# The low one-hots of four edges from one compare of paired 16-bit operands, in a graph network kernel

**Profiler page.** How to read it: one execution, slowest core, us unless ns; L and a number is a source line. 1 busy time by engine, 2 the same in 40 slices (tenths; PEclk the granted TensorE clock), 3 DMA queues, 4 the chain that set the end, 5 groups by cost and what they waited for, 6 DMA issues and landing times.

```text
span 5596.2 us, 65119 instructions
## 1 busy us (share of the span) xinstructions
PE 4769.5 (85%) x21358; PEld 3516.3 (63%) x21358; DVE 2488.2 (44%) x7334; ACT 3700.2 (66%) x3174; POOL 4060.0 (73%) x4195
## 2 busy tenths in 40 slices
PE   5566666668887999999899999989999988999997
PEld 3333333336665777777677777767777767777775
DVE  7698989872332333333233333333333332333333
ACT  3566666655665777777577777667776756777774
POOL 2677777777775777777677777767777776777776
PEclk9888888889998999999999999999999999999998
DMA  5655555557768777778777777977777787777775
GB/s 188 232 191 189 195 183 196 193 184 217 210 210 268 226 226 225 230 225 263 238 219 225 224 217 228 283 216 216 226 221 222 227 275 226 211 215 217 212 217 152
DMA packets 830915, 1222.41 MB, mean 218 GB/s; under 512 B 88449, under 2 KB 656130, under 8 KB 823954
## 3 DMA queue, kind: packets, MB, share of 16 engines
q1 hardware_dynamic: 629888, 669.78, 39.1%
q0 software_dynamic: 200288, 546.90, 31.6%
q10 hardware_dynamic: 434, 1.81, 0.1%
HBM read 1031.88 MB, written 186.25 MB: 218 GB/s over the span
## 4 chain that ended last, share of the span: by engine, by line
POOL 63%; issue 21%; PE 9%; DMA 3%; DVE 2%; ACT 1%; POOLq 1%; SPq 0%; DVEq 0%; ACTq 0%
POOL messages L825 63%; PE four_ps L1779 4%; DMA messages<-table,src_stage 2%; PE agg_ps L1669 1%; PE four_ps L1614 1%; DMA raw<-adjacency 1%; DVE gate_r L1176 0%; PE r_ps L1685 0%; ACT room L978 0%; PE z_ps L1685 0%; PE r_ps L1689 0%; PE r_ps L1622 0%; PE agg_ps L1676 0%; POOLq L156 0%; PE z_ps L1689 0%
## 5 line engine op out<-in xcount | busy, mean ns | idle before, releaser
L825 POOL DMA_INDIRECT messages<-table,src_stage x4151 | 4026.3, 970 | 1452.7 <-issue 1252.0
L1003 ACT ACTIVATE counts<-raw 128x2048 fp32r<-128x2048 uint8 x1624 | 2634.7, 1687 | 506.6 <-PE four_ps L1779 308.5
L1779 PE MATMUL four_ps<-counts,parts 128*128 128x512 f32 x11368 | 2789.5, 402 | 74.5 <-ACT counts L1003 58.0
L1779 PEld LDWEIGHTS four_ps<-counts,parts 128*128 128x128 f32 x11368 | 2148.4, 190 | 621.7 <-issue 165.3
L1275 DVE TENSOR_TENSOR selection<-agg_ps,dst_stage 128x1024 fp32r<-128x1024 bf16 x522 | 635.1, 1217 | 2407.0 <-PE agg_ps L1676 2406.2
L1669 PE MATMUL agg_ps<-messages,selection 128*128 128x256 f32 x4151 | 706.9, 318 | 379.9 <-DMA messages<-table,src_stage 379.1
L978 ACT ACTIVATE room<-four_ps 128x784 uint8<-128x784 f32 x832 | 632.4, 821 | 378.0 <-PE four_ps L1740 376.4
L1669 PEld LDWEIGHTS agg_ps<-messages,selection 128*128 128x128 f32 x4151 | 601.6, 209 | 441.2 <-DMA messages<-table,src_stage 440.1
L1740 PE MATMUL four_ps<-room 128*128 128x392 bf16 x1664 | 448.3, 377 | 258.7 <-DVE room L1410 125.5
L1409 DVE TENSOR_SCALAR room<-room 128x392 bf16<-128x392 f16 x1664 | 551.0, 331 | 75.5 <-PE four_ps L1740 74.1
L1740 PEld LDWEIGHTS four_ps<-room 128*128 128x128 bf16 x1664 | 122.8, 105 | 551.4 <-DVE room L1410 242.3
(11 more groups left out here) (174 smaller groups left out, 2477.0 us busy)
## 6 DMA issues: line engine op xcount, KB each, us to landing
raw<-adjacency SPq DMA_DIRECT2D x812, 448.0 KB
adjacency<-room SPq DMA_DIRECT2D x52, 1568.0 KB, 6.1
messages<-table,src_stage POOLq DMA_INDIRECT x4151
parts<-table SPq DMA_DIRECT2D x35, 1792.0 KB, 12.9
table<-table_stage SPq DMA_DIRECT2D x108, 512.0 KB, 5.7
h_old<-states SPq DMA_DIRECT2D x120, 256.0 KB, 5.0
states<-h_new SPq DMA_DIRECT2D x108, 256.0 KB, 4.6
table<-room SPq DMA_DIRECT2D x12, 512.0 KB, 3.1
```

The costliest lines, as they stand in the source:

```text
L825: nc.gpsimd.indirect_dma_start(messages[:, slot, t, :, :].rearrange("p i f -> p (i f)").bitcast(F32), None, table[k.layer % 2], bass.Indir ...
L1003: nc.scalar.activation(to, of, ACT.Copy).then_inc(expanded, 1)
L1779: last = mm(strip_ps, parts[:, block, half, :], counts[:, p % 2, at, :], start=(p == 0 and at == 0 and half == 0), stop=(p == PIECES - 1 a ...
```

**Old kernel.**

| | us |
|---|---|
| median of 3 runs | 5607.37 (5604.68 to 5607.86) |
| span of the profiled execution, from the first to the last instruction (the time that the page gives for it) | 5596.2 |
| first gather at | 169.09 |
| last gather of the building stage at | 1241.28 |
| first gather of the next stage at | 1252.10 |

**Task.**

```python
h = jnp.maximum(x @ enc_w1.T + enc_b1, 0.0) @ enc_w2.T + enc_b2
def step(h, w):
    m = h @ w
    agg = jax.ops.segment_sum(m[src], dst, num_segments=n_nodes)
    gi = agg @ gru_wih.T + gru_bih
    gh = h @ gru_whh.T + gru_bhh
    ...
    return ((1.0 - z) * n + z * h, None)
```

**Change tried.** The lows get a tile of their own, `low_keys`, in bfloat16, with each value written twice, side by side. ACT writes it with a broadcast over the pair, so the bank that holds both keys and lows is evicted in two instructions. In `one_hots`, the four compares at L1410 (a float16 row of column numbers against a per-partition scalar) go. After the four compares with the keys stands one `tensor_tensor` over the whole set: column numbers, repeated over the four subs, against the pairs of lows, repeated 64 times over the columns. Both inputs are 16 bits wide, and the innermost dimension has two elements at step 1. It, not the last `tensor_scalar`, signals `hot`. `key_hot`, the matmuls and the outputs stay as they were.

```diff
--- before.py
+++ after.py
@@ -376,7 +376,8 @@
         sum_rows = carve(CHUNK)
         assert taken[0] <= BUILD_ROOM
         taken[0] = BUILD_ROOM
-        edge_keys = carve(2 * SUBS)
+        edge_keys = carve(SUBS)
+        low_keys = carve(2 * SUBS, BF16, 2)
         key_hot = [carve(SET * KEYS, BF16, 2).rearrange("p (t k) -> p t k", t=SET) for _ in range(HOTS - 1)]
         low_hot = [carve(SET * P, BF16, 2).rearrange("p (t k) -> p t k", t=SET) for _ in range(HOTS - 1)]
         key_cols = carve(KEYS, FP16, 2)
@@ -923,8 +924,17 @@
 
             for i in range(KEY_BANKS):
                 act.wait_ge(keys_turned, i + 1)
-                n = min(CHUNK, 2 * SUBS - i * CHUNK)
-                nc.scalar.activation(edge_keys[:, i * CHUNK:i * CHUNK + n], key_ps[i % 2][:, 0:n], ACT.Copy).then_inc(keys_out, 1)
+                first = i * CHUNK
+                n_keys = max(0, min(CHUNK, SUBS - first))
+                n_all = min(CHUNK, 2 * SUBS - first)
+                if n_keys:
+                    last = nc.scalar.activation(edge_keys[:, first:first + n_keys], key_ps[i % 2][:, 0:n_keys], ACT.Copy)
+                if n_all > n_keys:
+                    at = first + n_keys - SUBS
+                    lows = key_ps[i % 2][:, n_keys:n_all].rearrange("p (t f) -> p t f", f=1)
+                    last = nc.scalar.activation(low_keys[:, 2 * at:2 * (at + n_all - n_keys)].rearrange("p (t f) -> p t f", f=2),
+                                                lows.broadcast_to([P, n_all - n_keys, 2]), ACT.Copy)
+                last.then_inc(keys_out, 1)
 
             def gates(v, j):
                 n = j * P
@@ -1407,8 +1417,10 @@
                 for t in range(SET):
                     at = m * SET + t
                     ops.tensor_scalar(key_hot[m % HOTS][:, t, :], key_cols, edge_keys[:, at:at + 1], None, ALU.is_equal)
-                    last = ops.tensor_scalar(low_hot[m % HOTS][:, t, :], key_cols[:, 0:P], edge_keys[:, SUBS + at:SUBS + at + 1], None, ALU.is_equal)
-                last.then_inc(hot, 1)
+                pairs = low_keys[:, 2 * m * SET:2 * (m + 1) * SET].rearrange("p (t o f) -> p t o f", o=1, f=2)
+                columns = key_cols[:, 0:P].rearrange("p (t o f) -> p t o f", t=1, f=2)
+                ops.tensor_tensor(low_hot[m % HOTS].rearrange("p t (o f) -> p t o f", f=2), columns.broadcast_to([P, SET, P // 2, 2]),
+                                  pairs.broadcast_to([P, SET, P // 2, 2]), ALU.is_equal).then_inc(hot, 1)
 
             def building(k):
                 c0 = k.c0
```

**Forecast.** GpSimd's gathers, each with a 0.30 us idle piece, were taken as the bound. Lengthening -8 us and evictions +1 gave -7 from the median 5607.4: 5600, shaded to 5599 us; range 5568 to 5630.

**Outcome.** Faster: a run takes 0.66% less time than it did.

The changed kernel takes 5575.67 us (median of 4 runs, 5567.24 to 5579.59), the kernel before 5607.61 (4 runs, 5604.68 to 5610.81): ratio 0.9934, 95% interval 0.9922 to 0.9946. That is 32 us less, where the prediction said 8 less.

A forecast was written before the change was run, and what follows sets the result against it.

The forecast's parts named there:

- own sign: Building stage: prediction is wrong if gathers' mean moves by more than 0.03 us, or GpSimd waits for DVE or PE.
- What bounds the kernel: Building stage: GpSimd's gathers bound it, lengthened 66 us by DVE; relieving DVE of 125 us is worth nothing.
- The price of the new compare: Each set's two-input 16-bit 128x512 compare on DVE takes 0.42 us, with ends at 0.34 and 0.69 us.
- what it runs beyond the first 0.13 us: Gather's start: the gather loses what a DVE operation runs beyond the gather's first 0.13 us; examples 0.37 and 0.20 us.
- The first gather: Key evictions ahead of the first gather: eight instead of seven, costing 1 us, with 0 and 1.6 as ends.
- L1409 keeps its 50 us: Building stage: the 1664 key compares go on lengthening gathers by 50 us; the removed low compares account for 16 us.
- random position: Building stage: engines lie at random against each other, so an operation blocking w us of starts costs w²/2 on average.
- the two terms, 50 + 8: Building stage's lengthening after the change: 50 us from key compares plus 8 us from the new compare, sum 58 us.
- The in-step rival: Building stage: gathers at 1.25 us fall into step with sets of 1.26 us; about 5574 us, chance 0.27.
- Not fast: Building stage: the new compare takes 0.69 us; 5629 us if engines lie at random, 5658 if in step; chance 0.12.
- The second point: Around 0.64 us into a gather, the new compare also blocks: 14 us more, 5614 us; chance 0.12.
- DVE the bound: Building stage: up to 125 us of DVE would come back, 5482 us, capped at 5541; chance 0.03.

The follow-up runs named there:

- e1: Kernel before with the same eight compares of a set reordered, four key compares first, then four low ones; 5597.6 us, ratio 0.9995.
- e3: Kernel before with one two-input low compare per set, its second input a single float32 value repeated; 5628.9 us, ratio 1.0049.
- e5: Kernel before with a small one-operand reduction into a spare column added behind each set; 5576.4 us, ratio 0.9953.
- e4: Changed kernel with a small reduction added between the last key compare and the new compare of each set; 5561.8 us, ratio 0.9927.
- e9: Changed kernel with the new compare moved ahead of the four key compares; 5548.3 and 5549.1 us, ratios 0.9902 and 0.9906.
- e2: Kernel before without the low compares, except for the first three sets, so counts are not the reference's; 5548.8 us, ratio 0.9901.
- after_again: Changed kernel measured once more, unaltered, beside other runs; 5567.9 us, ratio 0.9943 against the kernel before.
- e8: Changed kernel with each set's key compares also made one two-input compare, keys written in pairs; 5598.5 us, ratio 0.9998.
- e6: Kernel before with low compares 256 columns wide instead of 128, except for the first three sets; 5621.6 us, ratio 1.0035.
- e12: Changed kernel with the new compare between the second and third key compare of each set; 5573.5 us, ratio 0.9953.

**Why the prediction was right in sign and short in size.**

The range held and the direction was right, but by its own sign the prediction's account was wrong: it would be if the gathers' mean moved by more than 0.03 us, and the mean moved by 0.052, and by 0.044 in the second profile.

**What bounds the kernel: right.** The gain is the gathers' lengthening and nothing else that I can find. DVE's load as the cause is refuted from four sides: e1 has the same load and the same operations as before and the same time; e3 has about the load of before (820 + 283 - 172 = 931 us for 949) and is slower by 28; e5 and e4 have more load than their partners, and are faster or no slower; e9 has the changed kernel's load and is 20 us faster. The 125 us taken from DVE (129 measured) were worth nothing by themselves, as priced.

**The price of the new compare: right.** 0.42 us was predicted, 0.413 measured; the form with a single repeated float32 value takes 0.681 (e3). The Trainium skill's page "Vector Engine (DVE) Microarchitecture Reference", section 5.1, asks for operands of 2 bytes and an innermost step of 1 before a two-source instruction takes two elements a cycle. These two rows agree; since e3's second input meets neither condition, they don't tell which of the two matters. Its loss at the gathers' starts was put at 8 us and measured 11.4 and 13.6, and the sum "what it runs beyond the first 0.13 us" held at 0.20, 0.48 and 0.77 us lost.

**The first gather: right.** +1.3 us for a predicted 1.

**The step that failed: "L1409 keeps its 50 us", and with it that removing L1410 brings only 16.** The prediction split 66 us over two kinds of compare by random position and let each keep its share. That its sum gave just the 66 us measured was luck: the gathers before did not lie at random, and 43 us came from 146 of them at one place. The runs show that the share belongs to the sequence, at equal position too (e5: 0.00 us behind the reduction, 0.13 to 0.28 behind a low compare; e1: 0.77 against 0.05). Without the low compares the key compares cost 4 us at the gathers' starts (e2). Right behind low compares, key compares cost each gather that began beside them 0.14 us (before) and 0.31 (e1); in a run right behind the new compare 0.02 (e9) to 0.10 (166 gathers in after_again, 16.2 us). So the two terms, 50 + 8, measured 11.0 + 11.4 in the first profile and 15.0 + 13.6 in the second. By the gathers' means the lengthening went from 66 to 24 us in the first profile and to 30 in the second, where 58 was forecast; 66 - 30 = 36 is about what the medians show, 32 and 34 us less.

**The in-step rival: its number right, its mechanism in part.** It drew 5574 from a cheap step of 1.25 us. Such gathers exist (701.72, 702.97), and the bad step of 1.57 us did not survive, as it said. But the step that came is one of 1.46 us in which each gather loses 0.20 to the new compare; the rest of the gain is the key compares becoming mostly harmless, for which it gave no reason.

**The other rivals.** Not fast: excluded by 413 ns, but e3 shows its place and nearly its price: 22 us over the kernel before by the working, 28 measured, though two errors cancel in this. Gathers that began under the slow compare lost 85 us for 37 worked out, since 317 starts were caught for 146, and the 50 us beside it for L1409 weren't there (8 us). The second point: a two-input compare of 0.98 us that starts up to 0.03 us behind the gather's start runs across the whole of it, and over 100 such gathers lost nothing (e8), so it falls. That the key compares hold a gather at a later point as well, as the prediction has it, is right: gathers ended 0.12 to 0.15 us behind the end of a key run in e1, e2 and e3. DVE the bound: refuted as above.

**What stays open.** Why a key compare so often holds a gather when a low compare of the one-input form stands right ahead of it, and mostly lets it in when the new compare or a pause does. The low compares' shortness isn't it (e6). A slow two-input compare ahead has the same effect at the later point (e3), and even in the changed kernel 4 gathers of one profile and 13 of the other were held for 0.8 us or more. And why the new compare is cheaper in front than behind; e12, with it in the middle, is as dear as behind, which fits with the pause ahead of it being what counts. No run put the pause elsewhere and kept the order.

**What to carry to other kernels.**

When the bounding engine's instructions are lengthened by another engine, read the lengthening per pair in the timeline, sorted by what ran right ahead, before it is charged to a kind of instruction: two periodic engines fall into step, and the cost of an operation isn't its own. Then try the order of the other engine's operations, for it costs nothing to move them: here the best kernel is the changed one with its compare in front, 5549 us (0.990 of before), some 20 us better than the change as made. What a two-input operation can take from a single gather grows with its length (at most 0.2, 0.5 and 0.8 us with 0.41, 0.68 and 0.98), but the sum depends on the step that the engines fall into: 2 to 22 us in all with 0.41 us, by what stands ahead of it (1.6 in e4, 21.8 in e12), some 63 with 0.68 and 52 with 0.98.

**What the runs showed that I had not expected.**

- A run of four key compares can hold one gather for nearly all of its length (1.78 us in e1, for 0.95 free) or not at all (701.72, 0.95); 8 and 12 of them in a row held gathers to 2.3 and 3.25 us (e2). Behind low compares holding is common, behind the new compare or a pause rare, and some such gathers remain in most profiles.
- More DVE work made the kernel faster: 72 us of reductions, 25 us gained (e5).
- The same 416 + 1664 compares cost 24 to 30 us of lengthening in one order and 13 to 15 in another.
- Pairs of repeated 16-bit values give a two-input compare of 128x512 in 413 to 422 ns and of 128x1568 in 975: (975 - 413) / 1056 = 0.53 ns an element.
